# An LSTM loop on one core: half B's gates first, four gates in one tanh, and the cell's tanh taken from the terms

## The edit

In place of three-gate tanh operations and separate ones for the output gates, each half has all four gates in one bank (order o, i, f, g) and one tanh. Half B is closed first by TensorE and goes first through ScalarE and VectorE. The tanh of the cell no longer reads the cell: it is given the two terms, one as its input with scale 0.5, the other as its bias, and so the array now holds half the cell. The cell itself is formed later on VectorE, and GpSimd multiplies it by 0.5 for the next step's terms. The tanh of A and of z are two instructions now. TensorE takes the products in the order in which the parts of the state come: B's high, B's low, A's high, A's low, then z.

```diff
@@ -46,8 +46,9 @@
 ONES = (96, 97)
 XE_HI = list(range(52, 92))
 XE_LO = list(range(98, P)) + list(range(20, 30))
-C_ONE = 80.0
+C_ONE = 40.0
 SATURATE = 60.0
+APART = 8
 
 
 VECS = ['L0_gnn_b_gcn', 'L1_gnn_b1', 'L1_gnn_b2', 'L1_gnn_bn1_gamma', 'L1_gnn_bn1_beta', 'L1_gnn_bn1_mean',
@@ -625,37 +626,34 @@
         z_in = ph.sb("z_in", [P, UL], F16)
         z_hi = ph.sb("z_hi", [P, 1], F16)
         h_hi, h_lo = ph.sb("h_hi", [P, 2, KF], F16), ph.sb("h_lo", [P, 2, KF], F16)
-        acted_a, acted_b = ph.sb("acted_a", [P, 4, 2]), ph.sb("acted_b", [P, 4, 1])
-        terms_a, terms_b = ph.sb("terms_a", [P, 2, 2]), ph.sb("terms_b", [P, 2, 1])
-        acted_oa, acted_ob = ph.sb("acted_oa", [P, 2]), ph.sb("acted_ob", [P, 1])
+        acted = ph.sb("acted", [P, 5, 3])
+        terms = ph.sb("terms", [P, 2, 3])
+        cells, halves = ph.sb("cells", [P, 3]), ph.sb("halves", [P, 3])
         o_scaled, tanh_c = ph.sb("o_scaled", [P, UL, 3]), ph.sb("tanh_c", [P, UL, 3])
         ps_a, ps_b = ph.ps("ps_a", [P, 2, 512]), ph.ps("ps_b", [P, 2, 512])
-        ps_oa, ps_ob = ph.ps("ps_oa", [P, 2, 512]), ph.ps("ps_ob", [P, 2, 512])
         cleared = ph.sem("cleared")
-        a_ready, oa_ready, b_ready, ob_ready = (ph.sem(n) for n in ("a_ready", "oa_ready", "b_ready", "ob_ready"))
-        a_acted, oa_acted, b_acted, ob_acted = (ph.sem(n) for n in ("a_acted", "oa_acted", "b_acted", "ob_acted"))
+        a_ready, b_ready, a_acted, b_acted = (ph.sem(n) for n in ("a_ready", "b_ready", "a_acted", "b_acted"))
         a_terms, b_terms, oa_scaled, ob_scaled = (ph.sem(n) for n in ("a_terms", "b_terms", "oa_scaled", "ob_scaled"))
-        a_cell, b_cell, a_tanh_c, b_tanh_c = (ph.sem(n) for n in ("a_cell", "b_cell", "a_tanh_c", "b_tanh_c"))
+        new_cells, halved = ph.sem("new_cells"), ph.sem("halved")
+        a_tanh_c, z_tanh_c, b_tanh_c = (ph.sem(n) for n in ("a_tanh_c", "z_tanh_c", "b_tanh_c"))
         a_hi, a_lo, b_hi, b_lo, z_split, z_ready = (ph.sem(n) for n in ("a_hi", "a_lo", "b_hi", "b_lo", "z_split", "z_ready"))
         h_kept = ph.sem("h_kept")
         block = ph.block()
         ZAT = 64
+        ORDER = (3, 0, 1, 2)
         AZ, BB = slice(0, 2), slice(2, 3)
 
         @block.tensor
         def _(pe):
             def from_inputs(par, at, steps):
                 z = z_in[:, at:at + BL]
-                for gate in range(3):
-                    pe.matmul(ps_a[:, par, gate * BL:(gate + 1) * BL], w_in[:, 3 * gate, :], z,
-                              start=gate == 0, stop=False, skip_group_check=True)
-                    pe.matmul(ps_a[:, par, ZAT + gate * BL:ZAT + (gate + 1) * BL], w_xe[:, gate, :], steps,
+                for at, gate in enumerate(ORDER):
+                    pe.matmul(ps_a[:, par, at * BL:(at + 1) * BL], w_in[:, 3 * gate, :], z,
+                              start=at == 0, stop=False, skip_group_check=True)
+                    pe.matmul(ps_a[:, par, ZAT + at * BL:ZAT + (at + 1) * BL], w_xe[:, gate, :], steps,
                               start=False, stop=False, skip_group_check=True)
-                    pe.matmul(ps_b[:, par, gate * BL:(gate + 1) * BL], w_in[:, 3 * gate + 1, :], z,
-                              start=gate == 0, stop=False, skip_group_check=True)
-                pe.matmul(ps_oa[:, par, 0:BL], w_in[:, 9, :], z, start=True, stop=False, skip_group_check=True)
-                pe.matmul(ps_oa[:, par, ZAT:ZAT + BL], w_xe[:, 3, :], steps, start=False, stop=False, skip_group_check=True)
-                pe.matmul(ps_ob[:, par, 0:BL], w_in[:, 10, :], z, start=True, stop=False, skip_group_check=True)
+                    pe.matmul(ps_b[:, par, at * BL:(at + 1) * BL], w_in[:, 3 * gate + 1, :], z,
+                              start=at == 0, stop=False, skip_group_check=True)
 
             pe.wait_ge(cleared, 8)
             from_inputs(0, UL - BL, mem.xe_parts[:, 0:BL])
@@ -663,52 +661,40 @@
                 t = i * UL
                 for u in range(UL):
                     par, s, before = u // BL, u % BL, (u - 1) % 2
-                    a, b, oa, ob = (ps[:, par, :] for ps in (ps_a, ps_b, ps_oa, ps_ob))
-
-                    def by_hi(out, half, k, gates=range(3)):
-                        for gate in gates:
-                            at = (gate if gate < 3 else 0) * BL + s
+                    a, b = ps_a[:, par, :], ps_b[:, par, :]
+
+                    def by_hi(out, half, k):
+                        for at, gate in enumerate(ORDER):
                             m = gate * F + half * P
                             for part in range(2):
-                                ins = pe.matmul(out[:, at:at + 1], w_rec[:, k, part, m:m + P], h_hi[:, before, k:k + 1],
-                                                start=False, stop=False, skip_group_check=True)
-                        return ins
-
-                    def by_lo(out, half, k, gates=range(3)):
-                        for gate in gates:
-                            at = (gate if gate < 3 else 0) * BL + s
+                                pe.matmul(out[:, at * BL + s:at * BL + s + 1], w_rec[:, k, part, m:m + P], h_hi[:, before, k:k + 1],
+                                          start=False, stop=False, skip_group_check=True)
+
+                    def by_lo(out, half, k):
+                        for at, gate in enumerate(ORDER):
                             m = gate * F + half * P
-                            ins = pe.matmul(out[:, at:at + 1], w_rec[:, k, 0, m:m + P], h_lo[:, before, k:k + 1],
+                            ins = pe.matmul(out[:, at * BL + s:at * BL + s + 1], w_rec[:, k, 0, m:m + P], h_lo[:, before, k:k + 1],
                                             start=False, stop=False, skip_group_check=True)
                         return ins
 
-                    O = (3,)
+                    pe.wait_ge(a_acted, t + u + 1)
+                    pe.wait_ge(b_hi, t + u + 1)
+                    by_hi(b, 1, 1)
+                    by_hi(a, 0, 1)
+                    pe.wait_ge(b_lo, t + u + 1)
+                    by_lo(b, 1, 1)
                     pe.wait_ge(a_hi, t + u + 1)
                     by_hi(b, 1, 0)
+                    pe.wait_ge(a_lo, t + u + 1)
+                    by_lo(b, 1, 0).then_inc(b_ready, 1)
+                    by_lo(a, 0, 1)
                     by_hi(a, 0, 0)
-                    pe.wait_ge(b_hi, t + u + 1)
-                    by_hi(a, 0, 1)
+                    by_lo(a, 0, 0)
                     pe.wait_ge(z_ready, t + u + 1)
-                    for gate in range(3):
-                        pe.matmul(a[:, ZAT + gate * BL + s:ZAT + gate * BL + s + 1], w_in[:, 3 * gate + 2, :], z_in[:, u:u + 1],
-                                  start=False, stop=False, skip_group_check=True)
-                    pe.matmul(oa[:, ZAT + s:ZAT + s + 1], w_in[:, 11, :], z_in[:, u:u + 1],
-                              start=False, stop=False, skip_group_check=True)
-                    pe.wait_ge(a_lo, t + u + 1)
-                    by_lo(a, 0, 0)
-                    pe.wait_ge(b_lo, t + u + 1)
-                    by_lo(a, 0, 1).then_inc(a_ready, 1)
-                    by_lo(b, 1, 1)
-                    by_lo(b, 1, 0)
-                    by_hi(b, 1, 1).then_inc(b_ready, 1)
-                    for k in range(KF):
-                        by_hi(oa, 0, k, O)
-                        last = by_lo(oa, 0, k, O)
-                    last.then_inc(oa_ready, 1)
-                    for k in range(KF):
-                        by_hi(ob, 1, k, O)
-                        last = by_lo(ob, 1, k, O)
-                    last.then_inc(ob_ready, 1)
+                    for at, gate in enumerate(ORDER):
+                        last = pe.matmul(a[:, ZAT + at * BL + s:ZAT + at * BL + s + 1], w_in[:, 3 * gate + 2, :], z_in[:, u:u + 1],
+                                         start=False, stop=False, skip_group_check=True)
+                    last.then_inc(a_ready, 1)
                     if s == BL - 1:
                         from_inputs(1 - par, u - BL + 1, mem.xe_parts[:, bass.ds(t + (u + 1), BL)])
 
@@ -719,36 +705,32 @@
                 for u in range(UL):
                     n = t + u + 1
                     par, s = u // BL, u % BL
-                    in_a = ps_a[:, par, 0:2 * ZAT].rearrange("p (c r) -> p c r", c=2)[:, :, 0:3 * BL].rearrange(
-                        "p c (g s) -> p g c s", g=3)[:, :, :, s]
+                    in_a = ps_a[:, par, 0:2 * ZAT].rearrange("p (c r) -> p c r", c=2)[:, :, 0:4 * BL].rearrange(
+                        "p c (g s) -> p g c s", g=4)[:, :, :, s]
+                    act.wait_ge(b_ready, n)
+                    act.activation(acted[:, 0:4, 2], ps_b[:, par, 0:4 * BL].rearrange("p (g s) -> p g s", g=4)[:, :, s],
+                                   ACT.Tanh, scale=0.5 / G_SCALE).then_inc(b_acted, 1)
+                    act.wait_ge(b_terms, n)
```

(87 more changed lines are left out.)

## The program it belongs to

```python
def step(carry, xt):
    h, c = carry
    gates = xt + h @ Whh.T
    i, f, g, o = jnp.split(gates, 4)
    c = jax.nn.sigmoid(f) * c + jax.nn.sigmoid(i) * jnp.tanh(g)
    h = jax.nn.sigmoid(o) * jnp.tanh(c)
    return ((h, c), h)
...
agg = jax.ops.segment_sum(x[src], dst, num_segments=N_NODES)
h = jax.nn.relu(agg @ W_gcn.T + b_gcn)
z = lstm_unbatched(h, Wih_e, Whh_e, bih_e, bhh_e)      # 10 units
out = lstm_unbatched(z, Wih_d, Whh_d, bih_d, bhh_d)    # 256 units
```

## The kernel as it stood

| | before |
|---|---|
| median of 3 runs | 3563.41 us (3555.12 to 3571.49) |
| profiled execution: time, span | 3573.11 us, 3571.3 us |
| busy: TensorE / VectorE / ScalarE / GpSimd | 80% / 58% / 32% / 28% of the span |
| the recurrent loop | about 387 to 1746 us of the span, 632 steps |
| one step, 1000.00 to 1002.14 us: TensorE / VectorE / ScalarE / GpSimd busy | 1.62 / 1.48 / 0.92 / 0.20 us |
| granted TensorE clock in the loop | 0.50 |

### One profiled run, no edit

One profiled execution on the slowest core, in us unless ns is written; L12 is line 12 of the kernel. 1 busy time (PEld: TensorE's weight loads), 2 busy tenths in 40 slices (PEclk: granted clock), 3 DMA queues, 4 the chain that ended last, 5 costly groups with the idle time before them and its releaser, 6 DMA issues. The chain is left out here.

```text
span 3571.3 us, 122686 instructions
## 1 busy us (share of the span) xinstructions
PE 2845.4 (80%) x44164; PEld 2032.0 (57%) x44164; DVE 2064.7 (58%) x10857; ACT 1154.8 (32%) x5313; POOL 999.1 (28%) x1406
## 2 busy tenths in 40 slices
PE   8798677777777777777576697469997978997985
PEld 6555577777777777777433333245554644554653
DVE  4476666666666666666554544225654554654562
ACT  0133344444444444444222233101114631112651
POOL 0265000000000000000073000017863527882530
PEclk9899555555555555555598655786777986876997
DMA  0233000000000000000052000003321223331210
GB/s 11 85 103 91 1 0 0 0 0 0 0 0 0 0 0 0 0 0 0 18 161 80 18 0 12 23 28 88 91 77 37 61 62 90 92 91 29 60 42 8
DMA packets 121110, 130.09 MB, mean 36 GB/s; under 512 B 74403, under 2 KB 93015, under 8 KB 120551
## 3 DMA queue, kind: packets, MB, share of 16 engines
q0 software_dynamic: 87040, 87.83, 9.2%
q1 hardware_dynamic: 31714, 37.24, 3.5%
q10 hardware_dynamic: 2306, 4.41, 0.3%
HBM read 124.83 MB, written 3.84 MB: 36 GB/s over the span
## 5 line engine op out<-in xcount | busy, mean ns | idle before, releaser
L673 PE MATMUL lstm_ps_b<-lstm_h_hi,lstm_w_rec 128*128 128x1 f16 x7584 | 390.5, 167 | 285.8 <-DVE lstm_h_hi L774 285.8
L673 PEld LDWEIGHTS lstm_ps_b<-lstm_h_hi,lstm_w_rec 128*128 128x128 f16 x7584 | 300.2, 105 | 337.7 <-DVE lstm_h_hi L774 337.7
L819 POOL TENSOR_TENSOR l_h_all<-lstm_o_scaled,lstm_tanh_c 128x2 f32 x632 | 124.5, 197 | 1276.7 <-DVE lstm_h_hi L774 1276.7
L763 DVE SCALAR_TENSOR_TENSOR lstm_terms_a<-lstm_acted_a 128x4 f32<-128x4 f32 x632 | 103.3, 164 | 403.4 <-ACT lstm_acted_a L725 403.4
L673 PE MATMUL lstm_ps_a<-lstm_h_hi,lstm_w_rec 128*128 128x1 f16 x7584 | 334.4, 167 | 0.0
L725 ACT ACTIVATE lstm_acted_a<-lstm_ps_a 128x6 f32<-128x6 f32 x632 | 111.2, 176 | 653.6 <-PE lstm_ps_a L681 653.6
L673 PEld LDWEIGHTS lstm_ps_a<-lstm_h_hi,lstm_w_rec 128*128 128x128 f16 x7584 | 295.9, 105 | 0.0
L1698 POOL DMA_INDIRECT mess_rows<-table,mess_index x170 | 215.6, 1268 | 249.2 <-DVE mess_index L1786 233.8
L778 DVE SCALAR_TENSOR_TENSOR lstm_h_lo<-lstm_tanh_c,lstm_o_scaled,lstm_h_hi 128x1 f16<-128x1 f32 x1264 | 274.5, 217 | 0.0
L1409 POOL DMA_INDIRECT scores_left<-table,scores_index x170 | 210.8, 1240 | 190.6 <-DVE scores_index L1497 151.0
L1411 POOL DMA_INDIRECT scores_right<-table_r,scores_index x170 | 209.7, 1234 | 51.8 <-issue 37.8
(11 more groups left out here) (375 smaller groups left out, 8151.8 us busy)
## 6 DMA issues: line engine op xcount, KB each, us to landing
gin_attr<-edge_attr SPq DMA_DIRECT2D x85, 125.0 KB
sums_dst_row<-dst_row SPq DMA_DIRECT2D x17, 312.5 KB, 3.5
sums_prev_row<-prev_row SPq DMA_DIRECT2D x17, 312.5 KB, 4.4
scores_attr<-small_attr_t SPq DMA_DIRECT2D x170, 15.6 KB, 2.6
scores_left<-table,scores_index POOLq DMA_INDIRECT x170, 4.2
scores_right<-table_r,scores_index POOLq DMA_INDIRECT x170, 3.9
mess_rows<-table,mess_index POOLq DMA_INDIRECT x170, 4.1
sums_rows<-x_table,sums_index POOLq DMA_INDIRECT x85
```

The costliest lines, as they stand in the source:

```text
L673: ins = pe.matmul(out[:, at:at + 1], w_rec[:, k, part, m:m + P], h_hi[:, before, k:k + 1], start=False, stop=False, skip_group_check=True)
L763: return dve.scalar_tensor_tensor(out=terms[:], in0=acted[:, 0:2, :], scalar=1.0, in1=acted[:, 2:4, :], op0=ALU.add, op1=ALU.mult)
L819: pool.tensor_tensor(mem.h_all[:, :, bass.ds(t + u, 1)].rearrange("p k one -> p (k one)"), o_scaled[:, u, 0:3:2], tanh_c[:, u, 0:3:2], ALU ...
```

## On the chip

Slower: a run takes 4.4% more time than it did.

The changed kernel took 3719.64 us, the kernel before 3565.11 us beside it: a ratio of 1.044, 95% interval 1.0408 to 1.0473. It is slower by about 154 us, where it was forecast faster.

The account below looks back on a forecast made before the run. Half A's ring was taken to bound each recurrent step: 0.72 + 0.42 + 0.06 + 0.65 + 0.20 = 2.05 us, 0.10 less than before. Over 632 steps that saves 63 us: 3488 us, range 3435 to 3550.

Parts of the forecast that it names:

- half A around the loop: Recurrent step followed along half A alone, gate tanh to next gate tanh: 2.05 us, 0.10 less than before.
- half B's pass of 0.8 us: Half B's tanh, terms, cell tanh and state, 0.8 us, claimed to fit beside half A's ring.
- the prediction's own 0.20 us: From TensorE's last load to half A's gate tanh: about 0.20 us, the product itself being 0.165.
- The part that was forecast to bring the gain: Cell taken out of half A's ring: 0.19 us from the cell's start to that of its tanh.
- the old duration: Half A's gate tanh to high state: only 0.19 us subtracted from 0.91, nothing added for the cell tanh's bias.
- the prediction's sum had 0.72: Half A's gate tanh to its high state: 0.91 - 0.19 = 0.72 us.
- the sum had 1.33: After A's high state: high and low state 0.42, TensorE's wake 0.06, 24 products 0.65, last load to tanh 0.20 us.
- the 0.10 us between the tanh of A's cell and A's state: Wait of A's state after its cell tanh, put down to VectorE being busy with half B; kept at 0.10 us.
- TensorE's granted clock: In the recurrent loop, expected to stay at 0.50, the 1.2 GHz level.
- GpSimd, from which the prediction feared a slower kernel: Two GpSimd operations a step stretch VectorE's chain or arrive late: 0.17 us, 3607 us; chance of slower 0.11.

## Review

### Why the prediction was wrong

**The main cause.** A step of the changed kernel is one ring through both halves: half B's gate tanh, terms, cell tanh and state, then half A's terms, cell tanh and state, then A's low state and the last products of half B. It takes 2.40 us, against 2.15 us before; over 632 steps that is 158 us, and the whole kernel lost 154. With half B's cell tanh taken out of this ring (B's state formed from a gate in its place, the tanh itself still done behind the others, so that no engine had fewer operations) the kernel took 3561.56 us, the time of the kernel before (ratio 0.9998, 0.9983 to 1.0013). Compared in a step without the turn of the loop of eight, it took 2.12 us and the changed kernel 2.37: B's pass on the ring costs 0.25 us a step.

**The step that failed.** The prediction followed half A around the loop and got 2.05 us; it had half B's pass of 0.8 us "fit beside this". It did not. The two passes share two engines that work in order. In the step of the changed kernel's timeline at 1000 us: on VectorE, A's terms stand in the program behind B's high state, which waits for the tanh of B's cell: A's gate tanh ended at 1001.53, its terms started at 1001.68. On ScalarE, A's gate tanh stands behind the tanh of B's cell: it started at 1001.37, 0.20 us after that tanh, though TensorE had begun the last weight load for A's gates at about 1000.99, and the prediction's own 0.20 us from there gives about 1001.2. So A's pass begins when B's is over.

**What each part of the change did.** With the merge of the four gates alone the kernel took 3660 us (+95 on 3566: 36 instead of 28 weight loads ahead of A's gate tanh, which starts 0.15 us later). With half B first as well, 3802 us (+142). With the tanh from the terms as well, and with it GpSimd's halving, the changed kernel, 3720 us (-83). The parts were taken up in this one order. The part that was forecast to bring the gain, the cell taken out of the chain, brought one, 83 us; the order took more than it gave. How the 142 us divide between VectorE's order and ScalarE's was not separated, as the run without B's pass changed both; TensorE's order stayed the same in that run.

**What was mis-sized.** The tanh of a cell was taken at the old duration; with a bias read from memory it takes 0.29 us for 0.20. Without the bias, one of the two terms then missing from the result, the kernel took 3600 us, 120 us less, which is 0.19 us for each of 632 steps, twice 0.09: both halves' tanh are on the ring. The Trainium skill, page "ScalarE: Activation LUTs", section "What ACT_TABLE_LOAD costs", says that each [128,1] pointer operand of an activation adds about 93 ns. The trace agrees: a mean of 294 and 295 ns with the bias, and 0.20 us without it.

On half A's own ring this was the one term that was off. With B's cell tanh out of the ring, A's gate tanh to its high state took 0.81 us, where the prediction's sum had 0.72; the rest (A's low state, the wake of TensorE, 24 weight loads and the way to the tanh) took 1.31, where the sum had 1.33.

The prediction also read the 0.10 us between the tanh of A's cell and A's state as VectorE being busy with half B, and counted it once. In the changed kernel VectorE stood idle 0.17 us ahead of A's state; the gap goes with the wait for two semaphores, and it stands in the ring three times: B's terms, B's state, A's state. With each of these waiting for one semaphore, and the same operations, the kernel took 3587 us, 133 us less, and the three gaps fell from 0.10 to 0.12 us to 0.03 and 0.04.

**What held.** TensorE's granted clock stayed at 0.50, the 1.2 GHz level. The products were not the limit of the changed kernel: in the step at 1000 us the weight loads stood idle for 0.43 us ahead of those for B's high state. GpSimd, from which the prediction feared a slower kernel, wasn't late: the halved cell lay ready some 0.5 us before the terms that read it (its multiplication ran from 1000.22 to 1000.41, the terms at 1000.97). A price of it that the runs show is the second semaphore that B's terms had to wait for: they start 0.12 us after their gate tanh, and 0.04 in the kernel without the halving, where they wait for one (1001.66 to 1001.70).

**Left open.** In every eighth step the terms of half B start 0.39 us after their tanh instead of 0.12; the step there took 2.64 us, some 0.27 more than its neighbours, about 0.03 us a step on the mean, or 21 us in all. It is the first step of a turn of VectorE's loop of eight. B's terms wait for a third semaphore there, but so they do in the fifth step of a turn, where they start 0.15 us after their tanh (993.75 to 993.90); the third semaphore thus explains little of it. That the jump back is the cause was read from its place and not tried.

### What to carry to other kernels

Draw the ring of a recurrent step through the queues of the engines, not through the data alone: two chains that are independent in the data of a step still run one behind the other where an engine that works in order has an operation of the first, with a long wait, ahead of a ready operation of the second. Then each small cost counts once for every chain on the ring, so it pays to look at what a ready operation still waits for: a second semaphore, or a bias from memory. Taking an operation out of a chain is a gain, but an order that lines up two chains can cost more than that.

### What the runs showed of the hardware

- On the ring of the changed kernel an operation of VectorE that waits for two semaphores starts 0.10 to 0.12 us after the operation that it waited for last has ended, one with a single wait 0.03 to 0.04. With the second wait moved to another operation that has time, the step fell from 2.40 to 2.19 us. It is not so at every place: in the kernel before, A's terms wait for a second semaphore in the first and the fifth of eight steps, and start 0.10 us after the gate tanh in the fifth (981.72 to 981.82), but 0.03 in the first (990.35 to 990.38).
- A tanh of 128x1 with a bias from memory takes 0.29 us instead of 0.20, and the next activation starts 0.20 us behind it instead of 0.11.
- With both costs gone (and with the bias one of the two terms) the kernel took 3482 us. TensorE's 28 loads of 27 ns between B's high state and the close of B's gates then ran without a pause, and A's low state was there before its turn; the trace thus makes them one of the limits, which no run tried.
